# Channel variances of two group norms: the squares split between VectorE and ScalarE

### Which function is being tuned?

```python
x = x + triangle_attention(_gn(x), ...)        # layer 0: LayerNorm, q k v, bias, softmax, gate, output
x = x + triangle_multiplication(_gn(x), ...)   # layer 1: LayerNorm, gated products, einsum, LayerNorm, gate

def _gn(v, G=32, eps=1e-05):                   # C_ = 32
    g = v.reshape(B_, H_, W_, G, C_ // G)
    m = jnp.mean(g, axis=(1, 2, 4), keepdims=True)
    s = jnp.var(g, axis=(1, 2, 4), keepdims=True)
    return ((g - m) / jnp.sqrt(s + eps)).reshape(v.shape)
```

### What was edited?

VectorE centers blocks 0 to 7, squares them with an accumulator, centers blocks 8 to 15, and centers blocks 16 to 23 once the scaled centering matrix is made. ScalarE squares blocks 8 to 23 alone. TensorE adds the two partial sums in PSUM with two matmuls, and waits for the last third of the centering ahead of the fifth and sixth quad. `BLOCKS` is 24, `QUADS` is 6.

```diff
--- before.py
+++ after.py
@@ -235,6 +235,7 @@
         mean_ready = sem("mean_ready")
         chan_centered = sem("chan_centered")
         chan_squared = sem("chan_squared")
+        chan_squared_third = sem("chan_squared_third")
         var_ready = sem("var_ready")
         root_ready = sem("root_ready")
         centering_ready = sem("centering_ready")
@@ -593,7 +594,7 @@
                     first_weights()
 
                 act.wait_ge(mean_ready, layer + 1)
-                act.activation(squares_t, raw_t[layer], ACT.Square, bias=stat[:, QUADS + 1:QUADS + 2],
+                act.activation(squares_t[:, BLOCKS // 3:], raw_t[layer][:, BLOCKS // 3:], ACT.Square, bias=stat[:, QUADS + 1:QUADS + 2],
                                accum_out=stat[:, QUADS + 2:QUADS + 3]).then_inc(chan_squared, 1)
                 act.wait_ge(var_ready, 2 * layer + 1)
                 act.activation(stat[:, QUADS + 4:QUADS + 5], stat[:, QUADS + 3:QUADS + 4],
@@ -817,13 +818,26 @@
                 dve.wait_ge(chan_mm, 2 * layer + 1)
                 dve.tensor_scalar(by_channel(1), bank_stat[:, 0:1], -1.0, None, ALU.mult).then_inc(mean_ready, 1)
                 dve.wait_ge(mean_ready, layer + 1)
-                dve.tensor_scalar(centered_t, raw_t[layer], by_channel(1), None, ALU.add).then_inc(chan_centered, 1)
+
+                def center(third):
+
+                    at = slice(third * BLOCKS // 3, (third + 1) * BLOCKS // 3)
+                    return dve.tensor_scalar(centered_t[:, at], raw_t[layer][:, at], by_channel(1), None,
+                                             ALU.add).then_inc(chan_centered, 1)
+
+                center(0)
+                dve.wait_ge(chan_centered, 3 * layer + 1)
+                dve.scalar_tensor_tensor(squares_t[:, 0:BLOCKS // 3], centered_t[:, 0:BLOCKS // 3], 1.0,
+                                         centered_t[:, 0:BLOCKS // 3], ALU.mult, ALU.mult,
+                                         accum_out=stat[:, 0:1]).then_inc(chan_squared_third, 1)
+                center(1)
                 dve.wait_ge(chan_mm, 2 * layer + 2)
                 dve.tensor_scalar(by_channel(3), bank_stat[:, 1:2], EPS, None, ALU.add).then_inc(var_ready, 1)
                 dve.wait_ge(root_ready, 2 * layer + 1)
                 link(dve.reciprocal(by_channel(5), by_channel(4)))
                 dve.tensor_scalar(centering_r[:, :].rearrange("p (f c) -> p f c", f=GROUP),
                                   centering[:, :, :].rearrange("p c f -> p f c"), by_channel(5), None, ALU.mult).then_inc(centering_ready, 1)
+                center(2)
                 if not layer:
                     weight_stacks()
                 else:
@@ -1093,9 +1107,11 @@
                     for q in range(RES_EARLY, QUADS):
                         res_transposes(q)
                     idle_products(IDLE_BANKS[0], IDLE[2])
+                pe.wait_ge(chan_squared_third, layer + 1)
+                pe.matmul(bank_stat[:, 1:2], mean, stat[:, 0:1], start=True, stop=False)
                 pe.wait_ge(chan_squared, layer + 1)
                 pe.matmul(bank_stat[:, 1:2], mean, stat[:, QUADS + 2:QUADS + 3],
-                          start=True, stop=True).then_inc(chan_mm, 1)
+                          start=False, stop=True).then_inc(chan_mm, 1)
                 if not layer:
                     more_weights()
                     idle_products(IDLE_BANKS[0], IDLE_FIRST[1])
@@ -1104,6 +1120,8 @@
 
                 pe.wait_ge(centering_ready, layer + 1)
                 for q in range(QUADS):
+                    if 4 * (q + 1) > 2 * BLOCKS // 3:
+                        pe.wait_ge(chan_centered, 3 * layer + 3)
                     if layer and q == QUADS // 2:
                         pe.wait_ge(res_copied, QUADS)
                     for n in range(4):
```

### What does the profiler show before the change?

The page is one execution under the profiler, slowest core; times in us unless marked ns, Lnnn a source line. Parts: engine busy times, 40 slices in busy tenths (PEclk is TensorE's granted clock), DMA queues, the critical chain, the costliest instruction groups (busy, mean ns, idle before and its releaser), DMA issues.

```text
span 269.5 us, 7214 instructions
## 1 busy us (share of the span) xinstructions
PE 233.2 (87%) x2570; PEld 192.6 (71%) x2570; DVE 210.7 (78%) x370; ACT 208.6 (77%) x954; POOL 144.2 (53%) x134
## 2 busy tenths in 40 slices
PE   7989956989999999999999999999779799396920
PEld 7979525667788888788888878888669565296920
DVE  4156974379999999999999999998657759959690
ACT  0847752699999999999999999999657755568680
POOL 5500020086777767777776777765300059986181
PEclk9979995599999999999999999999999999955795
DMA  8400046354445564444546543330000000000038
GB/s 135 70 11 0 18 119 242 129 176 168 156 153 177 183 214 157 167 159 141 181 152 218 181 154 131 123 120 2 0 2 0 2 2 1 1 2 0 0 57 120
DMA packets 42383, 27.12 MB, mean 101 GB/s; under 512 B 24372, under 2 KB 42332, under 8 KB 42348
## 3 DMA queue, kind: packets, MB, share of 16 engines
q1 hardware_dynamic: 36436, 25.88, 30.1%
q10 hardware_dynamic: 5784, 0.71, 1.8%
q0 software_dynamic: 128, 0.08, 0.3%
HBM read 1.36 MB, written 1.18 MB: 9 GB/s over the span
## 4 chain that ended last, share of the span: by engine, by line
PE 35%; ACT 32%; DVE 15%; issue 7%; DMA 3%; POOL 2%; SPq 2%; POOLq 1%; ACTq 0%; DVEq 0%
ACT maps L698 25%; PE psum L1245 6%; PE psum L1110 5%; PE psum L1209 3%; PE psum L1256 3%; DVE maps L841 2%; PE psum L1293 2%; SPq L415 2%; PE psum L1298 2%; DVE u_full L982 2%; PE psum L1212 2%; PE psum L1210 2%; ACT shared L596 2%; PE psum L1235 2%; PE psum L1316 2%
## 5 line engine op out<-in xcount | busy, mean ns | idle before, releaser
L698 ACT ACTIVATE maps<-psum,neg_max 96x96 f32<-96x96 f32 x384 | 123.4, 344 | 8.0 <-DVE neg_max L959 6.2
L512 POOL TENSOR_TENSOR maps<-maps,rden 96x768 f32<-96x768 f32 x48 | 70.4, 1467 | 46.3 <-DMA u_st<-u_split 24.0
L698 ACT ACTIVATION_READ_ACCUMULATOR maps<-psum,neg_max 96x1 f32 x384 | 81.1, 211 | 0.0
L975 DVE COPY turned<-psum 96x1024 f32<-96x1024 f32 x48 | 58.5, 1219 | 8.9 <-PE psum L1245 8.9
L959 DVE TENSOR_REDUCE neg_max<-psum 96x8 f32<-96x768 f32 x48 | 45.8, 954 | 8.1 <-PE psum L1212 7.9
L1245 PE MATMUL psum<-ident,maps 96*96 96x96 f32 x384 | 40.1, 247 | 0.7 <-POOL maps L512 0.7
L1209 PE MATMUL psum<-u_st,x_stack 128*96 128x384 f32 x96 | 37.6, 391 | 3.2 <-DMA u_st<-u_split 2.6
L1210 PE MATMUL psum<-bias_hi,ident_r 128*96 128x384 f32 x96 | 33.7, 351 | 0.0
L1212 PE MATMUL psum<-bias_lo,ident_r 128*96 128x384 f32 x96 | 33.7, 351 | 0.0
L1245 PEld LDWEIGHTS psum<-ident,maps 96*96 96x96 f32 x384 | 32.1, 126 | 1.1 <-POOL maps L512 1.0
L1256 PE MATMUL psum<-turned 128*32 128x96 f32 x768 | 25.8, 252 | 0.8 <-DVE turned L975 0.8
(11 more groups left out here) (180 smaller groups left out, 430.3 us busy)
## 6 DMA issues: line engine op xcount, KB each, us to landing
u_st<-u_split SPq DMA_DIRECT2D x96, 192.0 KB
x_stack<-shared SPq DMA_DIRECT2D x40, 96.0 KB, 2.0
maps<-in_x SPq DMA_DIRECT2D x8, 144.0 KB, 3.5
x_stack<-shared SPq DMA_DIRECT2D x4, 144.0 KB, 2.2
out_y<-maps SPq DMA_DIRECT2D x6, 96.0 KB, 3.1
out_y<-maps ACTq DMA_DIRECT2D x6, 96.0 KB, 3.5
bias_lo<-gate_sb SPq DMA_DIRECT2D x24, 12.0 KB
x_stack<-shared SPq DMA_DIRECT2D x4, 48.0 KB, 1.9
```

Of the source, the lines that this page charges most:

```text
L512: pool.tensor_tensor(at, at, rden[:, rows, :].unsqueeze(3).to_broadcast([N, 2, H, N]), ALU.mult).then_inc(probs_ready, 1)
L698: e = act.activation(probs[:, k % SLOTS, n, h], bank_s[r % 4][0:N, h * N:(h + 1) * N], ACT.Exp, bias=neg_max[:, r % BODY, h:h + 1], accum_ ...
L975: dve.tensor_copy(turned[0:N, j % 2].rearrange("p r x -> p (r x)"), psum[0:N, 2 * BANK:4 * BANK]).then_inc(t_ready, 1)
```

### How fast was the old version?

| what | value |
|---|---|
| median of 3 runs | 271.28 us |
| the profiled execution's own time | 271.38 us |
| span of that execution | 269.5 us |
| mean granted TensorE clock | 0.925 |
| PE / DVE / ACT / POOL busy | 87% / 78% / 77% / 53% |
| ScalarE square of layer 0, layer 1 (L596) | starts at 13.03 us, at 197.73 us |
| first centering matmul of layer 0, layer 1 (L1110) | 16.83 us, 201.53 us |

### Faster or slower?

Run time went down by 0.6%.

| | before | after |
|---|---|---|
| median, us | 271.07 (22 runs, 269.30 to 272.16) | 269.49 (22 runs, 267.63 to 271.81) |
| ratio after : before | | 0.994, 95% interval 0.9915 to 0.9965 |
| the profiled execution's own time, us | 271.38 | 269.28 |
| span of that execution, us | 269.5 | 267.5 |
| its mean granted TensorE clock | 0.925 | 0.927 |

The kernel is faster by 1.6 us; times 271.07 the interval is 0.95 to 2.3 us. The averages of all runs, 270.9 and 269.6, differ by 1.3 us. All ratios leave out the runs more than 1.5% above the fastest of their kernel, so a ratio need not be the quotient of the two medians printed beside it.

The account below looks back on a forecast made before the run. Each layer was taken as bound by a serial chain: ScalarE square, channel matmul, four tiny steps, TensorE centering. Shorter chains give 0.7 us, 2.2 if the clock drop goes; predicted 269.3 us, range 268.6 to 270.9.

Parts of the forecast that it names:

- the two shorter stages: Between channel mean and centering matmuls: 0.68 us less 0.3 to 0.4, about 0.35 us a layer, 0.7 us in both.
- a clock drop: Granted clock falling to 0.50 in layer 0's centering blocks; if it stays away, up to 1.6 us more, somewhat likelier than not.
- The first term: The shorter serial chain ahead of the centering blocks, about 0.35 us a layer, 0.7 us in both.
- the second: The term for layer 0's centering blocks: TensorE's shorter idle gap may keep the clock drop away, winning up to 1.6 us.
- The slower case that was named: VectorE third about 0.3 us late, clock drop also onto layer 1's centering blocks, costing 1.6 us: about 272.2 us; slower 0.04.
- ScalarE's square: In each layer, 768 columns fewer at 0.88 ns save 0.68 us; ScalarE done 1.64 us after the mean.
- VectorE's third: Ahead of the channel matmul: centering 0.47 to 0.6 us, two-operand pass 0.95, accumulator read; about 1.6 to 1.7 us.
- The second channel matmul: On TensorE after the partial sums: most of a second 0.40 us returns to the path, 0.3 to 0.4 a layer.
- The other two thirds of the centering: On VectorE, one during the channel matmuls, one behind the scaled matrix while four quads run over 3.5 us; both hidden.
- the forecast's lower case: The clock drop in layer 0's centering blocks stays, so only the two layers' shorter chains count: 0.7 us.

### Why the prediction came out, and where it did not

The forecast was 269.3 us, in a range of 268.6 to 270.9: 0.7 us from the two shorter stages, and up to 1.6 us from a clock drop that was held somewhat likelier to vanish than not. The measured median is 269.49. The number came out nearer than its parts. A point 2.0 us below the 271.28 us known then counts 1.3 of the 1.6 us, more than the stated odds give (0.8 to 0.9 us, so about 269.7), and with the drop gone the two terms make 2.3 us where 2.2 was written. The first term was too small, the second did not come in the profiled execution, and the 0.7 us that the medians show beyond the stages has no shown cause. That the two errors met is luck. The slower case that was named, 272.2 us, leaves out the 0.3 us a layer by which it has VectorE run late; with them it is about 272.8.

The main cause of the gain is the shorter serial stretch between a layer's channel mean and its centering matmuls: 3.34 us for 3.80 in both layers, 0.92 us in sum, whatever the clock did. Shortening that stretch gives time without the split: with ScalarE squaring three quarters of the blocks and nobody the rest, stages of 3.32 us gave 1.4 us (0.3 to 2.4); with half of the blocks, stages of 2.83 us gave 2.4 us (1.5 to 3.4). In layer 1 alone 0.96 us less gave 0.9 us (0.2 to 1.6), while the split in layer 1 alone, 0.46 us less, showed no gain (-1.1 to 0.9).

Point by point:

- ScalarE's square, forecast 0.68 us shorter at 0.88 ns a column, became 0.64 us shorter (2217 to 1577 ns, 0.83 ns a column). Right within 0.04; the forecast's slope took another activation, of 384 columns, for its short end.
- VectorE's third, forecast done 1.6 to 1.7 us behind the mean, together with ScalarE's sum: 14.32 against 14.37 us, 1.62 and 1.67 us behind the mean. Its parts were 0.62 us of centering, 0.96 of squaring and 0.08 for the accumulator. The Trainium skill, "VectorE: DVE Perf Modes", section "The TRN2 errata — SBUF-src ops pay a fixed extra latency per instruction", gives (N + 151)/0.96 ns for an fp32 `tensor_tensor` add of N elements. Carried over to this pass it makes an estimate of 957 ns for 768 columns, and the trace agrees with 959.
- The second channel matmul, forecast to bring 0.3 to 0.4 us back: it put 0.24 us on the chain. This term was mis-sized. Alone, a channel matmul is 0.38 to 0.40 us from start to result, but two in a row overlap in part, the second ending 0.24 us behind the first. So a stage gave 0.46 us and not 0.35, and the sum was 0.92 us and not 0.7.
- The other two thirds of the centering were forecast as hidden, and are: the one behind the scaled matrix is done 0.5 us after TensorE starts, which reaches it only in the fifth of six quads.
- The clock drop in the centering matmuls of layer 0, forecast as likelier gone than not because the idle gap ahead of the channel matmul shrinks from 0.95 to about 0.3 us: this step missed in the profiled execution, where the gap was 0.27 us and the matmuls still took 7.16 us. The gap does not decide it in a single execution. With the same layer-0 code the drop was there once (TensorE busy for 0.73 of the microsecond from 14 to 15 us) and away once (0.74), and in two kernels without any gap there it was present. Whether a shorter gap makes the drop rarer stays open: of nine profiles in which it can be read, the three with the gap of 0.95 us all have it (6.85 to 7.16 us), and of the six with 0.47 us or less three have it (7.16 us) and three don't (5.50 us), too few to tell. The Trainium skill, "TensorE: Matmul & The Clock Gate", section "What's actually happening", says that the window in which the chip watches TensorE's activity is free-running and does not restart with a kernel. By that, one program may meet it differently from one execution to the next; these executions agree, but no run here isolates it.
- So 0.92 us stands in the place of the forecast's lower case, and the measured 1.6 us (0.95 to 2.3) lies above it, though in the profiled pair the drop had not gone. That pair shows where its own further lead came from: 1.19 us ahead of the first exponential, of which 0.94 us lies between the first score matmul and that exponential (2.29 us for 3.23), where the score matmuls met the full clock, 0.33 us of earlier input, 0.33 us in the attention, less 0.71 us lost behind the centering of layer 1, nearly all of it where the low clock reached over the output matmuls (1.72 us for 1.04). The 1.19 us need not come from the change: of two kernels altered in layer 1 alone, one had that stage at 21.70 us and the other at 22.72 (after the change 21.72, before 22.91).

What stays open: the 0.7 us between the 0.92 us removed and the 1.6 us measured. Two rivals stand. One is the clock. The split in layer 0 alone gave 1.6 us, at least 0.7, for 0.46 us removed, at a mean clock of 0.930 where the kernel before had 0.925 in the same rounds. In the unchanged kernel 0.931 goes with 269.9 us and 0.919 with 272.2; by a straight line through its 71 runs, an estimate, 0.7 us would be left of the gain at an equal clock. But half of the square taken out in layer 0 alone gave 2.8 us, at least 1.7, for 0.96 us removed, at 0.931 where the kernel before had 0.929, so the mean clock does not carry that excess. The whole change, in both layers, stood at 0.925, and the clocks of the runs it was measured against are not known. The other rival is the idle gap of layer 0, which each of these cuts in layer 0 also shortens. Filling it with idle matmuls in the kernel before, with nothing shortened, gave 1.2 us (0.3 to 2.1), as much as the excess; why is not shown, as the one profile of that kernel is of an execution that took 414.9 us.

### What carries over to other kernels?

When a serial step is split over two engines, price the join too: here the channel matmuls start 0.68 us earlier behind the mean (1.68 for 2.36 us) and their second one gives 0.22 of it back; it takes the trace of two such operations in a row to size it, as one alone is longer than what the second adds. Cut two traces at the same points of the program before believing that a difference belongs to a change; of 2.06 us between this pair, 0.92 us lay where the code differed. For an effect under one per cent in a kernel whose clock moves, take twenty runs and not three, and cut the same stretch twice as far as well: that stood clear of the scatter (2.4 us, at least 1.5), where the split in layer 1 alone did not (-0.1 us, -1.1 to 0.9). Compare the mean clock with that of the unchanged kernel in the same rounds: it was 0.925, 0.923 and 0.929 in three sets of rounds here.

### What did the runs show of the hardware?

- The three runs of the kernel before that were known at first lay within 0.10 us (271.27 to 271.37); 22 runs of it span 2.86 us (269.30 to 272.16). Three equal times say little about a kernel's spread.
- The low stretch of the clock before the end lasted about 17 us in the kernel before and 20 us after the change, and ended at nearly the same time, 252.9 and 252.1 us, though the work under it had moved 2.7 us. So after the change all of the output matmuls fell inside it, at 1.2 GHz, and took 1.72 us for 1.04.
- One execution, of the kernel before with idle matmuls added, took 414.9 us with the centering matmuls of layer 0 at 11.2 us, where the full clock otherwise gave 5.5, while the granted clock read 1.00 throughout. The clock column does not show every way in which TensorE slows down.
